# A three-stage pipelined block on one core: a new order inside each step, and the next input's normalise moved to ScalarE

## The chip, the cores and the metric

One core of a Trainium2 chip. The metric is the device time in microseconds (us) of one execution of the whole kernel, as the median of three executions. Five engines work side by side and meet through semaphores: TensorE (PE; its weight loads are PEld), VectorE (DVE), ScalarE (ACT), GpSimd (POOL) and SyncE (SP, whose queue issues most DMAs). Each takes its instructions in the order in which they are written, so an instruction that waits also holds all that stands behind it on its engine.

## The reference, cut to what matters

Eight inputs x[s] of 128 rows by 512 columns pass through four residual blocks, each with a layer norm ahead of it:

```
x = x + tanh(g_xattn[0]) * autocorrelation(layernorm(x), ctx, ctx)
x = x + tanh(g_ffn[0])   * hard_gated_ffn(layernorm(x))
x = x + tanh(g_xattn[1]) * latent_attention(layernorm(x), ctx)
x = x + tanh(g_ffn[1])   * headwise_mlp(layernorm(x))
layernorm(v) = (v - mean(v)) / sqrt(var(v) + 1e-5)
```

The first block finds by Fourier transforms the nine best delays of each channel and mixes delayed copies of the context with softmax weights. The second picks one hidden unit in each block of 32 (a hard choice by the largest value, the first of equals) and sums what the picked units give. The third is 16-head attention over the context, the fourth a small MLP for each head on permuted columns.

## The kernel before, in words

The eight inputs run through a software pipeline of steps t = 0 to 8. In step t the first block (the code's letter a) works on input t, the second (b) on input t-1 and the third (c) on input t-2; the fourth and the rest of input 7 come in a last step. Steps 2 to 7 hold all three letters and are alike; step 1 has a and b, step 8 has b and c. For each engine one function step writes out by hand which piece of which block comes next, and this order is all that schedules the work. A piece waits on counted semaphores for what it reads and for the buffer that it overwrites.

PSUM has eight banks. Banks 0 and 1 serve block a (and the attention scores), 4 to 7 block b, 2 and 3 block c.

The pieces that the change and the prediction touch, in the order of a step:

- ffn_T (PE L779, ACT L535): TensorE turns the normalised input of block b into bank 4; ScalarE copies it out twice (L537, and L539 rounded for the split products); VectorE's transposed_low (L1257) takes the remainder x1T_lo, which hidden waits for.
- context_coefficients (PE L726): two products j = 0, 1 of the transform tables with the context; ScalarE copies them by six instructions (L510).
- gate_1, gate_high, gate_low, gate_2(q): the small gate product (L784), its rounded copy r_s on ScalarE (L541) with its remainder on VectorE (L1173), and four products of r_s with c2 (L793), q = 0 to 3; the first three are 512 wide, the last 256. All go through bank 5, so gate_2(q) waits until VectorE has read the one before (b_eq).
- mask(q) (DVE L1180): five instructions that turn gate_2(q) into a 0/1 mask: a maximum over blocks, an equality, key (L1194, both inputs in SBUF), a second maximum, a second equality eq (L1198, both inputs in SBUF).
- hidden(q), masked_hidden(q), hidden_T(q), hidden_low(q), ffn_out(q): twelve products into bank 6 (L801), times the mask (DVE L1201), turned by TensorE into bank 4 (L812), copied rounded by ScalarE as hT_hi (L546), its remainder hT_lo by VectorE (L1262), and twelve products into bank 7 (L817). The last third of ffn_out waits for hT_lo (L828).
- attention_T, latents, queries, values, keys_low: block c's turn of the normalised x2 (L833), its small products (L838), ScalarE's copies of them kv_s, cq, ckv (L556), the products from cq and kv_s (L852, L848), and VectorE's remainder of kv_s (L1217).
- query_coefficients and corr_products: the transform of xn, the normalised input of block a (L737), and its products with the context's transform (DVE L1117), from which the correlations and then top_nine and top_weights follow.
- weights_T, weight_coefficients, mix_products, mixed: the softmax weights turned, transformed, multiplied (DVE L1157) and mixed (L773), then first_residual with the statistics of its result (L1163).
- statistics and normalise: bn_stats and bn_aggr on VectorE (L1107), two tiny GpSimd instructions for the inverse root (L422), and one VectorE instruction that subtracts the mean and scales (L1113). first_stats and first_normalise do this for the input of block a: in a step t the statistics of input t+1 are VectorE's last but one piece (L1370), and the normalise comes in step t+1 between transposed_low and mask(0) (L1308).
- result_T and result: x3 (n = 0) and its normalised form (n = 1) are turned into banks 2 and 3, copied by ScalarE and sent to HBM by a DMA on ScalarE's queue (L606). Both stand at the end of the step.

In steps 0 and 1 the weights of block b, which come in 17 pieces, are split into a rounded part (ScalarE) and a remainder. GpSimd takes most remainders: one instruction for each piece (L439) that reads two 128x1024 operands in SBUF. It holds pieces 12 to 16 back until mask(2) of step 1 has ended (L464).

The input x[t+1] is loaded by SP after the scores of step t (L398 to L402, L385).

```
pool.wait_ge(*b_sel.upto(0, 3))
split(*range(12, NPIECES))
```

Of the kernel before, what the change touches and what calls it, by code (L numbers as in the profile page):

```python
# [15 lines left out]
P = 128  # L16
# [82 lines left out]
def build(nc, x, ctx_v, ctx_t, gates, c1r, c2r_in, w1_in, w2_in, wq_in, wqk_in, wkv_in, wv_in, up_in, down_in,  # L99
          perm, fwd_in, inv_in, ident_in, desc_in, out, scratch):  # L100
    es = ExitStack()
    with es:
# [16 lines left out]
        neg_half = sb("neg_half", [P, 1])  # L119
        eps = sb("eps", [P, 1])  # L120
        c1 = sb("c1", [P, CT, P])
        c2_s = sb("c2_s", [P, INTER], F32R)
# [13 lines left out]
        vare = sb("vare", [P, 4, 1])  # L136
        rstd = sb("rstd", [P, 4, 1])
        xn = sb("xn", [P, D])
        work = sb("work", [P, 12, D])
# [66 lines left out]
        a_ln = sig("a_ln", 2)  # L206
        a_rstd = sig("a_rstd", 2)
        a_xn = sig("a_xn")
        a_kv = sig("a_kv", 2)
# [208 lines left out]
        def _(pool):  # L418
            pool.dma_start(desc[:], desc_in).then_inc(s_desc.sem, 16)
            pool.wait_ge(s_const, 2)  # L420

            def inverse_root(n, ln, done, s):  # L422

                pool.wait_ge(*ln.upto(s))
                pool.tensor_tensor(vare[:, n, :], mv[:, n, 1:2], eps[:], ALU.add).then_inc(done.sem, 1)  # L425
                pool.wait_ge(*done.upto(s, 1))
                pool.tensor_tensor(rstd[:, n, :], vare[:, n, :], neg_half[:], ALU.pow).then_inc(done.sem, 1)  # L427

            def split(*ns):
# [13 lines left out]
            def step(t, par, a, b, c):  # L443
# [10 lines left out]
                elif a:  # L454
                    if t > 1:
                        inverse_root(0, a_ln, a_rstd, t)
                    else:
                        pool.wait_ge(*a_xn.upto(1))
                        split(7, 8)
                        pool.wait_ge(*b_sel.upto(0, 1))  # L460
                        split(9)
                        pool.wait_ge(*a_nmx.upto(1))
                        split(10, 11)
                        pool.wait_ge(*b_sel.upto(0, 3))  # L464
                        split(*range(12, NPIECES))
                    inverse_root(1, b_ln, b_rstd, t)
                if c:
# [34 lines left out]
        def _(act):  # L502
# [20 lines left out]
            def delay_exps(s):  # L523
# [3 lines left out]
                for n in range(CT):  # L527
                    e = act.activation(e1[:, n, :], corr[:, n, :], ACT.Exp, bias=nmx[:, n:n + 1])
                e.then_inc(a_e1.sem, 1)

            def weights_T(s):
# [92 lines left out]
            def step(t, par, a, b, c):  # L624
                sa, sb_, sc = t, t - 1, t - 2
                if b:
                    ffn_T(sb_)
                if b:
                    gate_high(sb_)
# [52 lines left out]
                if b:  # L682
                    hidden_T(2, sb_)
                if b:
                    hidden_T(3, sb_)
                if c:
                    result(0, sc, not a)
                if not a:
                    gelu(0, 0, 2)
                if c:  # L690
                    result(1, sc, not a)
                if not a:
                    gelu(0, 2, 4)
            def last_step(sc):
# [14 lines left out]
        def _(pe):  # L709
# [15 lines left out]

            def context_coefficients(s):  # L726
                if first(s):
                    pe.wait_ge(s_fwd.sem, 16)
                pe.wait_ge(*s_c.upto(s))
                for j in range(2):  # L730
                    if j == 0:
# [219 lines left out]
            def step(t, par, a, b, c):  # L951
# [6 lines left out]
                if b:  # L958
                    ffn_T(sb_)
                if a and t != 1:  # L960
                    context_coefficients(sa)
                if b:
                    gate_1(sb_)
                if c:
                    attention_T(sc)
                if b:
                    gate_2(0, sb_)
                if c:
                    latents(sc)
                if b:  # L970
                    hidden(0, sb_)
                    gate_2(1, sb_)
# [21 lines left out]
                if b:  # L994
                    hidden_T(1, sb_)
                    gate_2(3, sb_)
                if a:
                    weights_T(sa)
                if b:
                    ffn_out(1, sb_)  # L1000
                if c:
                    probs_T(2, sc)
# [22 lines left out]
                if not a:  # L1025

                    pe.wait_ge(s_wd.sem, 16 * (CT + 1))
                    head_up(0)
                if c:
                    result_T(1, sc)  # L1030
# [65 lines left out]
        def _(dve):  # L1096
            nc.vector.memset(ckv[:], 0.0).then_inc(s_zeros, 1)
            nc.vector.memset(neg_half[:], -0.5).then_inc(s_const, 1)
            nc.vector.memset(eps[:], EPS).then_inc(s_const, 1)
            nc.vector.memset(nine[:], NEG).then_inc(s_const, 1)  # L1100
            nc.vector.memset(cq[:], 0.0).then_inc(s_const, 1)
            for n, carried in enumerate((c_vp, c_s, c_attT, c_x3, c_x3Tp, c_x3T, c_st)):
                nc.vector.memset(mx[:, 0, n:n + 1], 0.0).then_inc(carried.sem, carried.base)
            dve.wait_ge(s_const, 4)
            dve.wait_ge(s_zeros, 1)
# [193 lines left out]
            def step(t, par, a, b, c):  # L1299
# [5 lines left out]
                if b:  # L1305
                    transposed_low(sb_)
                if a and t != 1:
                    first_normalise(sa, par)  # L1308
                if b:
                    mask(0, sb_)  # L1310
                if c:
                    keys_low(sc)
                if b:
                    masked_hidden(0, sb_)
                if a:
# [25 lines left out]
                if b:  # L1341
                    hidden_low(1, sb_)
                    masked_hidden(2, sb_)
                    mask(3, sb_)
                if a:
                    mix_products(0, sa)
# [20 lines left out]
                if b:  # L1367
                    second_residual(sb_, 1 - par)
                if 0 < t < NB - 1:
                    first_stats(t + 1, 1 - par)  # L1370
                if b:
# [92 lines left out]
```

## Time and profile before

| | |
|---|---|
| median of 3 executions | 435.1 us (434.91 to 435.49) |
| the profiled execution's own time | 436.85 us |
| its span, first to last instruction | 435.0 us |
| TensorE's mean granted clock | 0.983 of full speed |
| busy share of PE, DVE, ACT, POOL | 90%, 75%, 49%, 17% |
| one step, steps 3 to 7 | about 44.6 us |

The profile is of one execution. Its time is 1.85 us over its span, and 0.4% over the median. Lines of the timeline give start, length, engine, line of the code, operation and tiles; behind a bracket stands how long the engine was idle before it, and what ended that. Engines pipeline neighbouring instructions, so the next may start some tens of ns before the one before it ends.

### The profile page before, as it was taken

To read this page: it belongs to the slowest core of one execution; us is meant where nothing else is said; L and a number is where in the kernel's file an instruction comes from. 1 tells how busy PE (TensorE), PEld (TensorE's weight loads), DVE (VectorE), ACT (ScalarE), POOL (GpSimd) and SP (SyncE) were. 2 spreads that over 40 slices of the span, in tenths; PEclk is the share of its full clock that TensorE was granted. 3 is DMA by queue.
4 is the path that set the end of the run, shared out by engine and by line. 5 is a ranking of instruction groups with operands and counts; after the bars stand their busy time and mean duration, and the time that the engine had idled before them with its cause. 6 is when DMAs were issued, how large, how long until landed. Compare 5 with 4: busy or idle time off the path is not lost.

```text
span 435.0 us, 7334 instructions
## 1 busy us (share of the span) xinstructions
PE 393.0 (90%) x2643; PEld 280.1 (64%) x2643; DVE 325.5 (75%) x728; ACT 212.6 (49%) x589; POOL 73.6 (17%) x99
## 2 busy tenths in 40 slices
PE   6987979999999899989998999899989898989872
PEld 3435756777678666866786768766876687655441
DVE  3857995998689868986898789978997694645511
ACT  5637331755274616561747163816471445486430
POOL 1276464000110011001100110011000410100333
PEclk9899999999999999999999999999999999999995
DMA  8865300020002000200120011001000580101341
GB/s 275 298 193 192 118 2 25 2 73 2 28 22 73 2 24 26 73 1 14 36 74 0 2 50 62 14 0 50 22 5 27 146 312 0 31 21 38 91 163 48
DMA packets 19107, 28.65 MB, mean 66 GB/s; under 512 B 1664, under 2 KB 10880, under 8 KB 19072
## 3 DMA queue, kind: packets, MB, share of 16 engines
q1 hardware_dynamic: 9552, 17.50, 12.3%
q0 software_dynamic: 1552, 6.42, 4.3%
q10 hardware_dynamic: 7968, 4.26, 3.4%
q8 instruction: 21, 0.34, 0.3%
q14 instruction: 14, 0.11, 0.1%
HBM read 22.02 MB, written 6.29 MB: 65 GB/s over the span
## 4 chain that ended last, share of the span: by engine, by line
PE 45%; DVE 34%; ACT 9%; issue 7%; POOL 3%; DMA 1%; ACTq 0%; DVEq 0%; SPq 0%; POOLq 0%
PE bank L829 9%; PE bank L713 7%; PE bank L776 6%; PE bank L809 6%; DVE nsmax L1227 4%; PE bank L771 3%; DVE eq L1191 2%; DVE work L1122 2%; PE bank L931 2%; PE bank L735 2%; DVE bmax L1189 2%; DVE work L1134 2%; POOL rstd L427 2%; DVE ffn L1206 2%; PE bank L901 2%
## 5 line engine op out<-in xcount | busy, mean ns | idle before, releaser
L587 ACT ACTIVATE probs_all<-bank,nsmax 128x128 f32<-128x128 f32 x128 | 45.1, 390 | 27.0 <-DVE nsmax L1227 27.0
L425 POOL TENSOR_TENSOR vare<-mv,eps 128x1 f32<-128x1 f32 x32 | 6.0, 189 | 297.9 <-DVE mv L1111 297.9
L550 ACT ACTIVATE hT_hi<-bank 128x512 fp32r<-128x512 f32 (+1 forms) x32 | 17.4, 544 | 76.6 <-PE bank L713 76.6
L829 PE MATMUL bank<-w_hi,hT_hi 128*128 128x512 f32 x112 | 35.7, 435 | 1.5 <-ACT hT_hi L550 1.2
L809 PE MATMUL bank<-w_hi,x1T_hi 128*128 128x512 f32 (+1 forms) x128 | 34.1, 388 | 0.8 <-issue 0.5
L829 PE MATMUL bank<-w_hi,hT_lo 128*128 128x512 f32 x112 | 32.1, 402 | 0.9 <-DVE hT_lo L1266 0.3
L809 PE MATMUL bank<-w_hi,x1T_lo 128*128 128x512 f32 (+1 forms) x128 | 31.3, 366 | 0.0
L829 PE MATMUL bank<-w_lo,hT_hi 128*128 128x512 f32 x112 | 31.3, 395 | 0.0
L809 PE MATMUL bank<-w_lo,x1T_hi 128*128 128x512 f32 (+1 forms) x128 | 31.3, 366 | 0.0
L776 PE MATMUL bank<-work,inv 128*128 128x512 f32 x64 | 29.0, 596 | 1.6 <-DVE work L1160 1.6
L713 PE MATMUL bank<-ident,probs_all 128*128 128x128 f32 x192 | 28.0, 274 | 1.7 <-ACT probs_all L587 0.9
L587 ACT ACTIVATION_READ_ACCUMULATOR probs_all<-bank,nsmax 128x1 f32 x128 | 29.3, 229 | 0.0
L713 PEld LDWEIGHTS bank<-ident,probs_all 128*128 128x128 f32 x192 | 22.6, 140 | 7.2 <-ACT probs_all L587 1.4
L1266 DVE TENSOR_TENSOR hT_lo<-bank,hT_hi 128x512 fp32r<-128x512 f32 (+1 forms) x32 | 19.8, 618 | 9.7 <-ACT hT_hi L550 9.6
L809 PEld LDWEIGHTS bank<-w_hi,x1T_hi 128*128 128x128 f32 x128 | 21.1, 188 | 7.6 <-issue 4.8
L829 PEld LDWEIGHTS bank<-w_hi,hT_hi 128*128 128x128 f32 x112 | 19.8, 189 | 9.5 <-issue 4.1
L829 PEld LDWEIGHTS bank<-w_hi,hT_lo 128*128 128x128 f32 x112 | 20.1, 188 | 8.9 <-DVE hT_lo L1266 4.9
L809 PEld LDWEIGHTS bank<-w_lo,x1T_hi 128*128 128x128 f32 x128 | 22.3, 188 | 4.4
L809 PEld LDWEIGHTS bank<-w_hi,x1T_lo 128*128 128x128 f32 x128 | 22.3, 188 | 4.4
L799 PE MATMUL bank<-c_s,r_s 128*128 128x512 f32 (+1 forms) x32 | 13.9, 434 | 12.1 <-DVE eq L1191 8.3
L1160 DVE TENSOR_TENSOR work<-bank,work 128x512 f32<-128x512 f32 x32 | 19.9, 683 | 6.6 <-PE bank L771 6.6
L829 PEld LDWEIGHTS bank<-w_lo,hT_hi 128*128 128x128 f32 x112 | 21.1, 188 | 5.1
(155 smaller groups left out, 880.3 us busy)
## 6 DMA issues: line engine op xcount, KB each, us to landing
probs_all<-in_w SPq DMA_DIRECT2D x8, 512.0 KB, 4.0
scratch<-probs_all ACTq DMA_DIRECT2D x14, 256.0 KB, 2.3
ctx_in<-in_ctx SPq DMA_DIRECT2D x8, 256.0 KB, 3.1
x_and_x<-in_x SPq DMA_DIRECT2D x8, 256.0 KB, 3.8
q_and_va<-in_ctx_t SPq DMA_DIRECT2D x8, 256.0 KB, 2.6
x_and_x2n<-in_w SPq DMA_DIRECT2D x3, 512.0 KB, 5.6
q_and_va<-in_w SPq DMA_DIRECT2D x3, 512.0 KB, 3.7
probs_all<-in_c2r SPq DMA_DIRECT2D x2, 448.0 KB, 7.9
```

Of the source, the lines that this page charges most:

```text
L427: pool.tensor_tensor(rstd[:, n, :], vare[:, n, :], neg_half[:], ALU.pow).then_inc(done.sem, 1)
L550: act.activation(hT_hi[:, 0:n], bank[4][:, 0:n], ACT.Copy).then_inc(b_hT.sem, 1)
L587: e = act.activation(pr[:, k % 2, r, :], score_bank(k, s)[:, r * P:(r + 1) * P], ACT.Exp, bias=nsmax[:, r, k:k + 1], accum_out=sums[:, r, ...
L713: m = pe.transpose(dst[:, k * P:(k + 1) * P], src[:, k * P:(k + 1) * P], ident[:])
L771: pe.matmul(bank[1 - j][:], fwd[:, 2 + j, :], wT, start=True, stop=True).then_inc(a_wf.sem, 1)
L776: m = pe.matmul(bank[1][:], inv[:, 2 + j, :], xo[:, j, :], start=j == 0, stop=j == 3)
L799: pe.matmul(bank[5][:, 0:n], r_s[:], c2_s[:, k0:k0 + n], start=True, stop=True).then_inc(b_int.sem, 1)
L809: m = pe.matmul(bank[6][:, 0:n], x[:, k, :], w[:, k, k0:k0 + n], start=j == 0, stop=j == len(passes) - 1)
L829: m = pe.matmul(bank[7][:], x[:, k * P:(k + 1) * P], w[:, k0 // P + k, :], start=q == 0 and j == 0, stop=q == nq - 1 and j == len(passes) - 1)
L1160: m = dve.tensor_tensor(xo[:, 2 * j + k, :], bank[1 - j][:], kf[:, 2 * j + k, :], ALU.mult)
L1227: dve.tensor_reduce(nsmax[:, :, k], score_bank(k, s)[:].rearrange("p (r t) -> p r t", t=P), AX, ALU.max, negate=True).then_inc(c_max.sem, 1)
L1266: dve.tensor_tensor(hT_lo[:, 0:n], bank[4][:, 0:n], hT_hi[:, 0:n].bitcast(F32), ALU.subtract)\
```

## The change

Nothing is computed otherwise but the normalise of block a's input for steps 2 to 7, which is now x*rstd + shift with shift = -mean*rstd, made by ScalarE (activation Identity with a scale and a bias column) and by two further tiny GpSimd instructions. Besides, pieces change places:

- TensorE: result_T(1) of an input goes from the end of its step to the next step, behind ffn_T (for input 6 it stays at the end of step 8). The second context product goes behind attention_T. hidden(0) goes ahead of latents. gate_2(3) goes from behind hidden_T(1) to behind ffn_out(1).
- ScalarE: result(1) follows result_T(1) to the next step, behind ffn_T's copies. The new normalise stands between hidden_T(2) and hidden_T(3).
- VectorE: masked_hidden(0) goes ahead of keys_low. The statistics of the next input go ahead of the mix products, directly behind mask(3). The normalise of steps 2 to 7 leaves.
- GpSimd: the inverse root for the next input, with the shift, comes first in a step (in step 1 behind the weight pieces).

```diff
+        neg_one = sb("neg_one", [P, 1])
+        shift = sb("shift", [P, 1])
+        a_shift = sig("a_shift", 2, -4)
...
 GpSimd
-            pool.wait_ge(s_const, 2)
+            pool.wait_ge(s_const, 3)
...
+            def first_root(s):
+                inverse_root(0, a_ln, a_rstd, s)
+                pool.tensor_tensor(shift[:], mv[:, 0, 0:1], neg_one[:], ALU.mult).then_inc(a_shift.sem, 1)
+                pool.wait_ge(*a_shift.upto(s, 1))
+                pool.wait_ge(*a_rstd.upto(s))
+                pool.tensor_tensor(shift[:], shift[:], rstd[:, 0, :], ALU.mult).then_inc(a_shift.sem, 1)
...
-                    if t > 1:
-                        inverse_root(0, a_ln, a_rstd, t)
-                    else:
+                    if t == 1:
                         pool.wait_ge(*a_xn.upto(1))
                         split(7, 8)
...
                         split(*range(12, NPIECES))
+                    if t < NB - 1:
+                        first_root(t + 1)
                     inverse_root(1, b_ln, b_rstd, t)
 ScalarE
+            def first_normalise(s, par):
+                act.wait_ge(*a_q.upto(s - 1))
+                act.wait_ge(*a_shift.upto(s))
+                act.activation(xn[:], x_in[par], ACT.Identity, scale=rstd[:, 0, :], bias=shift[:]).then_inc(a_xn.sem, 1)
...
                 if b:
                     ffn_T(sb_)
+                if t >= 3:
+                    result(1, t - 3, False)
                 if b:
                     gate_high(sb_)
...
                     hidden_T(2, sb_)
+                if 0 < t < NB - 1:
+                    first_normalise(t + 1, 1 - par)
                 if b:
                     hidden_T(3, sb_)
                 if c:
                     result(0, sc, not a)
                 if not a:
                     gelu(0, 0, 2)
-                if c:
-                    result(1, sc, not a)
                 if not a:
+                    result(1, sc, True)
                     gelu(0, 2, 4)
 TensorE
                     ffn_T(sb_)
+                if t >= 3:
+                    result_T(1, t - 3)
                 if a and t != 1:
-                    context_coefficients(sa)
+                    context_coefficients(sa, (0,) if c else (0, 1))
                 if b:
                     gate_1(sb_)
                 if c:
                     attention_T(sc)
+                if a and c:
+                    context_coefficients(sa, (1,))
                 if b:
                     gate_2(0, sb_)
+                    hidden(0, sb_)
                 if c:
                     latents(sc)
                 if b:
-                    hidden(0, sb_)
                     gate_2(1, sb_)
                 if a:
                     query_coefficients(sa)
...
                     hidden_T(1, sb_)
-                    gate_2(3, sb_)
                 if a:
                     weights_T(sa)
                 if b:
                     ffn_out(1, sb_)
+                    gate_2(3, sb_)
                 if c:
                     probs_T(2, sc)
...
                     head_up(0)
-                if c:
                     result_T(1, sc)
 VectorE
+            nc.vector.memset(neg_one[:], -1.0).then_inc(s_const, 1)
...
-                if a and t != 1:
-                    first_normalise(sa, par)
+                if t == 0:
+                    first_normalise(0, 0)
                 if b:
                     mask(0, sb_)
+                if b:
+                    masked_hidden(0, sb_)
                 if c:
                     keys_low(sc)
-                if b:
-                    masked_hidden(0, sb_)
                 if a:
                     corr_products(sa)
...
                     mask(3, sb_)
+                if 0 < t < NB - 1:
+                    first_stats(t + 1, 1 - par)
                 if a:
                     mix_products(0, sa)
...
                     second_residual(sb_, 1 - par)
-                if 0 < t < NB - 1:
-                    first_stats(t + 1, 1 - par)
                 if b:
                     third_normalise(sb_)
```

## Rows read from the trace of the kernel before

**Rows 1.** The page's chain of work that ended last, shares by engine.

```profile
PE 45%; DVE 34%; ACT 9%; issue 7%; POOL 3%; DMA 1%; ACTq 0%; DVEq 0%; SPq 0%; POOLq 0%
```

**Rows 2.** The chain in order of time, in steps 4 and 8: start, us, what.

```profile
162.98 1.72 PE bank L735 x4
...
172.34 1.20 DVE work L1122 x2
...
188.80 2.83 PE bank L829 x12
...
345.33 1.00 PE bank L845 x24
346.34 3.00 PE bank L809 x12
```

**Rows 3.** Timeline of TensorE, step 4.

```profile
165.44 0.66 PE L713 MATMUL bank<-ident,x_and_x2n 128*128 128x128 f32 x4
166.58 0.49 PE L799 MATMUL bank<-c_s,r_s 128*128 128x512 f32 x1 [0.48 <-DVE r_s L1177]
...
188.01 0.36 PE L799 MATMUL bank<-c_s,r_s 128*128 128x256 f32 x1 [1.12 <-DVE eq L1191]
```

**Rows 4.** Timeline of VectorE, step 4.

```profile
163.75 0.66 DVE L1109 BATCH_NORM_STATS2 bn<-x_and_x 128x6 f32<-128x512 f32 x1
...
164.84 0.55 DVE L1115 TENSOR_SCALAR x_and_x2n<-x_and_x2n,mv,rstd 128x512 f32<-128x512 f32 x1 [0.21 <-POOL rstd L427]
...
167.17 0.54 DVE L1115 TENSOR_SCALAR xn<-x_and_x,mv,rstd 128x512 f32<-128x512 f32 x1
...
189.69 0.68 DVE L1266 TENSOR_TENSOR hT_lo<-bank,hT_hi 128x512 fp32r<-128x512 f32 x1
...
193.83 2.48 DVE L1160 TENSOR_TENSOR work<-bank,work 128x512 f32<-128x512 f32 x4 [0.84 <-PE bank L771]
```

**Rows 5.** Timeline of ScalarE, end of step 4.

```profile
204.17 0.38 ACT L550 ACTIVATE hT_hi<-bank 128x256 fp32r<-128x256 f32 x1 [7.35 <-PE bank L713]
```

**Rows 6.** Timeline of VectorE, step 1, around mask(3).

```profile
57.31 0.68 DVE L1266 TENSOR_TENSOR hT_lo<-bank,hT_hi 128x512 fp32r<-128x512 f32 x1
...
59.42 0.66 DVE L1194 TENSOR_TENSOR key<-eq,desc 128x256 bf16<-128x256 bf16 x1
...
60.56 2.10 DVE L1198 TENSOR_TENSOR eq<-key,kmax 128x256 bf16<-128x256 bf16 x1
62.58 2.47 DVE L1160 TENSOR_TENSOR work<-bank,work 128x512 f32<-128x512 f32 x4
```

**Rows 7.** Timeline of GpSimd, step 1: remainders of weight pieces.

```profile
57.53 2.40 POOL L439 TENSOR_TENSOR w_lo<-probs_all,w_hi 128x1024 fp32r<-128x1024 f32 x1 [5.57 <-ACT w_hi L622]
60.01 2.37 POOL L439 TENSOR_TENSOR w_lo<-x_and_x2n,w_hi 128x1024 fp32r<-128x1024 f32 x1
62.45 2.44 POOL L439 TENSOR_TENSOR w_lo<-q_and_va,w_hi 128x1024 fp32r<-128x1024 f32 x1
```

**Rows 8.** Timeline of VectorE, step 2: the same two instructions of mask(3).

```profile
102.52 0.29 DVE L1194 TENSOR_TENSOR key<-eq,desc 128x256 bf16<-128x256 bf16 x1
...
103.30 0.42 DVE L1198 TENSOR_TENSOR eq<-key,kmax 128x256 bf16<-128x256 bf16 x1
```

**Rows 9.** Timeline of TensorE, step 1: the mixed product.

```profile
63.91 3.70 PE L776 MATMUL bank<-work,inv 128*128 128x512 f32 x8 [1.09 <-DVE work L1160]
```

**Rows 10.** TensorE by windows: stretch, its length, busy us, granted clock, DMA share, GB/s.

```profile
8.00:12.00 4.00, 2.57 (x11) 0.84 1.03 387
12.00:16.00 4.00, 3.90 (x17) 0.73 1.06 394
```

**Rows 11.** Timeline of all engines, step 8.

```profile
344.18 0.59 DVE L1177 TENSOR_TENSOR r_s<-bank,r_s 32x128 fp32r<-32x128 f32 x2 [0.39 <-ACT r_s L544]
...
347.13 0.27 ACT L564 ACTIVATE cq<-bank 64x128 f32<-64x128 f32 x1
...
349.40 1.05 PE L855 MATMUL bank<-cq,wqk 128*128 128x128 f32 x8
```

More of the change, by code:

```diff
@@ L724, in keep_up, with context_coefficients @@
                     pe.matmul(bank[3][:, 0:src.shape[1]], src[:, 0:P], src[:], start=True, stop=True)
-            def context_coefficients(s):
+            def context_coefficients(s, js=(0, 1)):
                 if first(s):
@@ L729, in context_coefficients @@
                 pe.wait_ge(*s_c.upto(s))
-                for j in range(2):
+                for j in js:
                     if j == 0:
@@ L1103, in _ @@
                 nc.vector.memset(mx[:, 0, n:n + 1], 0.0).then_inc(carried.sem, carried.base)
-            dve.wait_ge(s_const, 4)
+            dve.wait_ge(s_const, 5)
             dve.wait_ge(s_zeros, 1)
```

## The prediction, made before the changed kernel was run

> **What bounds the kernel now.** I read the chain of work that ended last first, then the timelines of TensorE, VectorE and ScalarE over step 4, then steps 1 and 8, where the order meets other neighbours. The chain is held by TensorE and VectorE in turn [rows 1]. In a full step it runs so: ffn_out(3) of the step before ends; VectorE adds the residual, takes the statistics, GpSimd makes the root, VectorE normalises; attention_T can start; from corr_products at 172.34 the chain is VectorE's, without a gap, until hT_lo(1) ends at 190.37 [rows 2, 4]; from there it is TensorE's, whose ffn_out(1) [rows 2] is followed by dense products up to mixed. The next corr_products come 44.6 us later, so a step gains only what this circle gains. What the reader is to see: TensorE's two marked waits in the first two thirds, 0.48 us ahead of gate_2(0) and 1.12 us ahead of gate_2(3) [rows 3], are waits for VectorE, and an order that only moves them doesn't shorten the circle.
>
> My sums are made on the profiled execution, 436.85 us with a span of 435.0; it stands 0.4% above the median of 435.1. A difference in us is carried to the median unchanged. About 0.2% (0.87 us) is what a measurement of this kernel can tell from no change.
>
> **Start of a full step (2 to 7).** Moving result_T(1) and result(1) behind ffn_T lets ScalarE copy x1 earlier and gate_1 start earlier. But attention_T waits for the third normalise (164.84 to 165.39; it starts at 165.44) [rows 3, 4], whose chain from ffn_out(3) the change doesn't touch. So what gate_1 gains TensorE spends waiting: nothing. Before, 1.14 us lay between the starts of attention_T and gate_2(0) [rows 3]. Now the second context product fills that place: the pair took 1.72 us [rows 2], so one is 0.86, and with the turn's 0.44 gate_2(0) comes 1.30 behind attention_T, 0.16 later. The wait of 0.48 us is filled, not saved.
>
> The normalise that leaves VectorE is 0.46 us of its stream [rows 4]. Between gate_2(0) and the query product TensorE issues the same pieces, only hidden(0) and latents change places; latents no longer wait some 0.2 us for their copy. So the query product comes about where it did (-0.1 to +0.1), and corr_products need it. keys_low needs ScalarE's kv_s, which follows latents, now a hidden (some 2.9 us) later; masked_hidden(0) goes ahead so as not to wait behind it. By my sum both conditions are met within 0.1 us of each other, 0.1 us ahead of the old 172.3. VectorE's 0.46 us become a wait. ScalarE pays for the normalise with one instruction of the length of a 512-wide copy, in a stretch where it idled 7.35 us [rows 5]. If that cover were gone, hidden_T(3) behind it would come that much later. The profile has no Identity with two columns; between 0.55 us (VectorE's normalise [rows 4]) and twice that, the cover holds. The Trainium skill (ScalarE: Activation LUTs, What ACT_TABLE_LOAD costs) adds about 93 ns for each column operand, an estimate of 0.8 us for 512 columns where the row has 0.55: by either the step is the same. The four GpSimd instructions start behind statistics that now lie ahead of the mix products; xn is due only in the next step.
>
> **Middle of a full step.** gate_2(3) no longer stands ahead of weights_T and ffn_out(1), so its 1.12 us go. Late next is ffn_out(1) itself: its last third waits for hT_lo(1), which VectorE delivers at 190.37 [rows 4] whatever TensorE does earlier. The eight products ahead of it are done by then in both orders. Then gate_2(3) comes on top, 0.2 us of issue. Against the 0.1 us won above, a step ends 0 to 0.15 us later; I take 0.05. Mask(3) now follows ffn_out(1), 0.9 us later than before. Statistics of 0.66 + 0.18 us [rows 4] follow; the 0.84 us that VectorE waited ahead of the mix products [rows 4] take up about one of the two, so these start 0.7 us later, at 194.5. Mixed at 197.68 still has both halves. If that cover (about 0.6 us) were gone, each step would pay the rest. x[t+1] is loaded behind the scores of the same step, well ahead of its statistics, and SP's queue is not reordered. Six steps: +0.3 us, bounds -0.6 and +0.9.
>
> **Step 1.** Here the same move costs real time, because GpSimd is splitting weights. Before, the two instructions of mask(3) that read two SBUF operands took 0.66 and 2.10 us [rows 6]; in step 2 the same took 0.29 and 0.42 [rows 8]. In both slow cases a GpSimd piece was already running, and each ended 0.15 to 0.28 us after that piece had ended (59.93, 62.38) [rows 6, 7]. Now hT_lo(1) ends at 57.99 as before, the last four products of ffn_out(1) take a third of 2.83 us [rows 2], to 58.97, gate_2(3) is there 0.36 us later [rows 3], and two 256-wide instructions of 0.42 [rows 8] bring key to 60.25. The piece that began at 60.01 runs until 62.38. So key ends at about 62.5, the maximum at 63.0, and eq meets the next piece (62.45 to 64.89): it ends at 65.15. The statistics, now behind it, end at 66.0, and the mix products start at 65.95 where they started at 62.58 [rows 6]: mixed starts at 67.25 instead of 63.91 [rows 9]. TensorE already waited 1.09 us there, so all of +3.3 us is on the path. Lower bound: by the bare lengths of rows 8 key, maximum, eq and statistics would end at 62.3, which is -0.3; with one block instead of two, +1.6. I take +3.3, as rows 6 show the block for these very instructions.
>
> By the Trainium skill (SBUF — State Buffer, Who interferes with whom) a VectorE instruction with two SBUF inputs and a GpSimd instruction that reads SBUF exclude each other, and the one issued first keeps the port for its whole length. By that rule step 1 pays +3.3, by the lengths of rows 8 -0.3; rows 6 and 7 agree with the rule.
>
> TensorE is then idle for about 4.4 us. In the stretch from 8 to 12 us TensorE worked 2.57 of 4 us, and its granted clock fell from 2.4 to 1.2 GHz: a mean of 0.84 there and of 0.73 in the next 4 us [rows 10], which is 0.16 x 4 + 0.27 x 4 = 1.7 us of lost work. The idle stretch of step 1 is emptier than that one. I take +1.7 us, in the mixed product (3.70 us [rows 9]) and after it; bounds 0 and 3.
>
> **Step 8** has no query product. gate_2(0) no longer waits 0.39 us for r_s [rows 11], and hidden(0) starts about when latents did, at 345.2. With 3.00 and 1.00 us [rows 2] latents end at 349.2. ScalarE's cq ended 1.07 us after latents (347.40 against 346.33 [rows 2, 11]), so queries start at 350.2 instead of 349.40 [rows 11]: +0.75. gate_2(3), which lay in a wait there, adds 0.2. Together +0.9; bounds 0 and 1.2. The extra memset lies under the first loads.
>
> **Sum:** 3.3 + 1.7 + 0.3 + 0.9 = 6.2 us, so 435.1 becomes 441.3 (the profiled execution 443.0, by the same difference).
>
> **The rivals.**
> *The block without the clock.* The granted clock holds through step 1: 4.5 us, 439.6. For it: the gap of 1.09 us there was followed by a mixed product of the usual 3.70 us [rows 9]. Against it: that gap is a quarter of the new one, and rows 10. 13%.
> *One block instead of two.* eq slips in ahead of the next piece: step 1 costs 1.6, and the clock holds: 2.8 us, 437.9. Against it: eq at 60.56 did not slip in. 12%.
> *No block in step 1.* The pieces run at other times than rows 7: -0.3 + 0.3 + 0.9, 436.0, no change by my bound. 6%.
> *Both waits are really saved.* The 0.48 and the 1.12 us go from each of six steps: -9.6, with the other terms -3.4, so 431.7, faster. Its place is hT_lo(1): it decides if that comes 1.1 us earlier against ffn_out(3), which needs corr_products at 171.2. For it: VectorE is on the chain and loses an instruction. Against it: the query product is TensorE's, and nothing ahead of it is shorter. 9%.
> *More than the sum:* the mix products become late in each full step, or the clock costs its upper bound: 444 or more. 5%.
>
> **How the numbers follow.** The forecast has 55%. The range 436.8 to 443.6 takes in the one-block case below and the bounds of clock and full steps above. Faster 0.09 is the saved-waits case, same 0.06 the no-block case, slower 0.85 the rest.
>
> **What would show it.** Right: in step 1 mask(3)'s key and eq last over 2 us each, mixed starts over 3 us later, and the granted clock dips to 1.2 GHz behind it; full steps keep 44.6 us, with TensorE waiting ahead of attention_T and inside ffn_out(1) instead of ahead of the gates; queries of step 8 wait for cq. Wrong: corr_products nearer to ffn_out(3) by over 0.3 us, steps shorter than 44.4 us, or key and eq at 0.3 and 0.4 us in step 1.

## The result, and the profile after

The changed kernel takes 442.8 us (median of four executions, 441.33 to 442.95) where the kernel before takes 435.0 in the same comparison (434.58 to 435.49): a ratio of 1.016, interval 1.014 to 1.0185. It is slower, by 7.8 us between the medians; the forecast was 441.3 and slower. The profiled execution took 442.95 us. Its page, with the chain's shares that answer to [rows 1]:

```profile
span 441.2 us, 7365 instructions
...
PEclk9999997999999999999999999999999999999997
...
PE 42%; DVE 40%; issue 7%; ACT 5%; POOL 4%; DMA 1%; ACTq 0%; DVEq 0%; POOLq 0%
```

VectorE's share of the chain rose by six points and TensorE's fell by three. Apart from the last slice, one has a low granted clock, the seventh (66 to 77 us), just behind step 1's long wait. I first lined the two traces up at fixed points and subtracted; this shows in which stretch the time went:

| stretch | change, us |
|---|---|
| start of the program to hT_lo(1) of step 1 (57.31, now 56.34) | -1.0 |
| from there to the start of mixed in step 1 (6.60, now 9.79) | +3.2 |
| length of mixed in step 1 (3.70, now 6.16) | +2.5 |
| step 2, up to its mixed | +0.3 |
| steps 3 to 7 (five times 44.61, now 44.91) | +1.5 |
| mixed of step 7 to the products of probabilities and values in step 8 (L901, now L920: 36.89, now 38.19) | +1.3 |
| the rest (66.77, now 65.20) | -1.6 |

The sum is +6.2, the difference of the spans. The last line, and 0.6 of the 1.0 us in the first, are no gain of the change: the profiled execution of before had two falls of the clock outside the changed stretches, one in its first step [rows 10], ahead of mixed of step 0 (at 24.77, now 24.16), and one at the end (0.88 from 420 to 425 us, 0.50 from 425 to 430, with TensorE at work). The profiled execution after lacks the first, and its last fall comes behind TensorE's last product (1.00 up to 435 us). The other 0.4 us of the first line do come with the change: from mixed of step 0 to hT_lo(1) of step 1 lie 32.5 us in the kernel before and in experiment 8, and 32.2 in the changed kernel, with the clock at 1.00 in all three. At the end of step 0 VectorE now waits 0.29 us for a GpSimd root, where it was 0.68; which part of the change brings that stays open. So the five lines between the first and the last cost 8.8 us, the change as a whole 8.4; between the medians lie 7.8.

**Step 1.** VectorE after, the rows that answer to [rows 6]:

```profile
56.34 0.68 DVE L1289 TENSOR_TENSOR hT_lo<-bank,hT_hi 128x512 fp32r<-128x512 f32 x1
...
59.35 2.17 DVE L1217 TENSOR_TENSOR key<-eq,desc 128x256 bf16<-128x256 bf16 x1
...
62.01 2.07 DVE L1221 TENSOR_TENSOR eq<-key,kmax 128x256 bf16<-128x256 bf16 x1
64.00 0.68 DVE L1132 BATCH_NORM_STATS2 bn<-x_and_x 128x6 f32<-128x512 f32 x1
...
64.82 2.45 DVE L1183 TENSOR_TENSOR work<-bank,work 128x512 f32<-128x512 f32 x4
```

GpSimd's weight pieces beside them, which answer to [rows 7]:

```profile
59.00 2.37 POOL L450 TENSOR_TENSOR w_lo<-x_and_x2n,w_hi 128x1024 fp32r<-128x1024 f32 x1
61.45 2.35 POOL L450 TENSOR_TENSOR w_lo<-q_and_va,w_hi 128x1024 fp32r<-128x1024 f32 x1
```

Read the ends. The first piece ends at 61.37 and key at 61.52; the second at 63.80 and eq at 64.08. Both instructions with two SBUF inputs were issued while a piece ran, and ended 0.15 and 0.28 us behind it, as in [rows 6, 7]. TensorE meanwhile, with what answers to [rows 9]:

```profile
66.13 6.16 PE L795 MATMUL bank<-work,inv 128*128 128x512 f32 x8 [4.16 <-DVE work L1183]
71.73 1.50 PE L848 MATMUL bank<-w_hi,hT_hi 128*128 128x512 f32 x4
```

And its windows (stretch, length, busy us, granted clock, DMA share, GB/s):

```profile
62.00:64.00 2.00, 0.00 (x0) 1.00 0.00 0
64.00:65.00 1.00, 0.00 (x0) 0.65 0.14 47
...
70.00:71.00 1.00, 1.00 (x2) 0.50 0.00 0
71.00:72.00 1.00, 1.00 (x4) 0.94 0.00 0
```

TensorE stood idle from about 62 to 66.1. Its granted clock fell from 2.4 to 1.2 GHz while it was idle and came back only at 71, so the whole mixed product ran at the lower level.

**A full step.** TensorE in step 4, the rows that answer to [rows 3]:

```profile
170.69 0.66 PE L732 MATMUL bank<-ident,x_and_x2n 128*128 128x128 f32 x4 [0.72 <-DVE x_and_x2n L1138]
...
171.65 0.79 PE L818 MATMUL bank<-c_s,r_s 128*128 128x512 f32 x1
172.28 1.10 PE L828 MATMUL bank<-w_hi,x1T_hi 128*128 128x512 f32 x4
...
176.18 0.51 PE L818 MATMUL bank<-c_s,r_s 128*128 128x512 f32 x1
176.52 1.02 PE L759 MATMUL bank<-xn,fwd 128*128 128x512 f32 x2
...
195.83 1.20 PE L848 MATMUL bank<-w_hi,hT_lo 128*128 128x512 f32 x4 [0.58 <-DVE hT_lo L1289]
196.87 0.28 PE L818 MATMUL bank<-c_s,r_s 128*128 128x256 f32 x1
```

Both old waits are gone from in front of gate_2(0) and gate_2(3), and two new ones stand elsewhere: ahead of attention_T for the third normalise, and in the last third of ffn_out(1) for hT_lo(1). VectorE in the same step, answering to [rows 4]:

```profile
170.09 0.55 DVE L1138 TENSOR_SCALAR x_and_x2n<-x_and_x2n,mv,rstd 128x512 f32<-128x512 f32 x1 [1.01 <-POOL rstd L430]
...
172.48 0.69 DVE L1212 TENSOR_REDUCE bmax<-bank 128x16 f32<-128x512 f32 x1 [0.49 <-PE bank L818]
...
177.05 0.58 DVE L1243 TENSOR_TENSOR kv_s<-ckv,kv_s 32x128 fp32r<-32x128 f32 x2 [0.52 <-ACT kv_s L578]
177.66 1.29 DVE L1145 TENSOR_TENSOR work<-bank,work 128x512 f32<-128x512 f32 x2
```

The normalise that left VectorE came back as waits: 0.49 ahead of mask(0) and 0.52 ahead of keys_low. The statistics that left the place ahead of the third normalise left a hole: before, VectorE waited 0.21 us there for GpSimd's root [rows 4], now 1.01.

**Step 8.** The queries (bank<-cq,wqk) wait for cq, as the prediction had it; hidden(0), the first line, waits for x1T_lo:

```profile
351.77 1.17 PE L828 MATMUL bank<-w_hi,x1T_hi 128*128 128x512 f32 x4 [0.32 <-DVE x1T_lo L1282]
...
356.93 1.16 PE L874 MATMUL bank<-cq,wqk 128*128 128x128 f32 x8 [0.68 <-ACT cq L580]
```

### The profile page after: what moved, and what is told of

Its sections match the earlier page's. It is cut to its first block, busy times and chain, and to the rows that moved or that the text cites. A ratio compares the mean times of both kernels' runs of the same rounds, so it can differ in the third digit from the quotient of the medians.

```text
span 441.2 us, 7365 instructions
## 1 busy us (share of the span) xinstructions
PE 396.0 (90%) x2643; PEld 278.7 (63%) x2643; DVE 325.4 (74%) x723; ACT 216.1 (49%) x595; POOL 74.6 (17%) x111
## 4 chain that ended last, share of the span: by engine, by line
PE 42%; DVE 40%; issue 7%; ACT 5%; POOL 4%; DMA 1%; ACTq 0%; DVEq 0%; POOLq 0%
PE bank L828 9%; PE bank L848 6%; PE bank L795 6%; PE bank L732 5%; DVE nsmax L1250 4%; PE bank L790 3%; DVE hT_lo L1289 3%; POOL rstd L430 3%; DVE bn L1132 2%; DVE work L1145 2%; DVE eq L1214 2%; DVE kmax L1219 2%; DVE bmax L1212 2%; PE bank L950 2%; DVE work L1157 2%
## 5 line engine op out<-in xcount | busy, mean ns | idle before, releaser
L795 PE MATMUL bank<-work,inv 128*128 128x512 f32 x64 | 31.5, 638 | 4.7 <-DVE work L1183 4.7
L1212 DVE TENSOR_REDUCE bmax<-bank 128x16 f32<-128x512 f32 (+1 forms) x32 | 19.8, 620 | 10.6 <-PE bank L818 10.6
L610 ACT ACTIVATE probs_all<-bank 128x512 f32<-128x512 f32 x28 | 16.0, 596 | 17.3 <-PE bank L732 17.3
L795 PEld LDWEIGHTS bank<-work,inv 128*128 128x128 f32 x64 | 12.5, 205 | 18.7 <-issue 12.8
```

The source lines that it names most:

```text
L610: act.activation(prT[:, k, :], score_bank(k, s)[:], ACT.Copy).then_inc(c_pT.sem, 1)
L795: m = pe.matmul(bank[1][:], inv[:, 2 + j, :], xo[:, j, :], start=j == 0, stop=j == 3)
L1212: dve.tensor_reduce(bmax[:, 0:nb], blocks(bank[5][:, 0:n]), AX, ALU.max).then_inc(b_bmax.sem, 1)
```

## The experiments

The theory: step 1 pays for gate_2(3)'s new place because mask(3) then meets GpSimd's pieces (block) and TensorE's long wait costs clock; full steps and step 8 pay the rest; the normalise on ScalarE pays nothing. The rivals are named in each expectation. Diffs are against the changed kernel, unless said otherwise. Each ratio is to the kernel before, timed on the same chip.

**1. gate_2(3) back to its old place in step 1 alone.**

```diff
                     hidden_T(1, sb_)
+                    if t == 1:
+                        gate_2(3, sb_)
...
                     ffn_out(1, sb_)
-                    gate_2(3, sb_)
+                    if t > 1:
+                        gate_2(3, sb_)
```

> The changed kernel with gate_2(3) put back ahead of weights_T in step 1 alone. Theory (in step 1 the later mask(3) meets two GpSimd pieces, 3.2 us, and the idle TensorE then loses its clock, 2.5 us): key and eq go back to about 0.66 and 2.1 us with only eq's block inside the path, the mix products start 0.9 us later than in the kernel before (the statistics), the granted clock holds, and the time falls by 4.8 us from 442.8 to about 438. Rival (the loss lies in the six full steps, where the statistics delay the mix products): under 1 us of change, about 442.

Measured: 439.4 us, ratio 1.0093 (1.0064 to 1.0121). key and eq took 0.65 and 2.10 us, as before the change. But the statistics of 0.84 us still lie ahead of the mix products, TensorE's wait became 1.88 instead of 1.09 us, and in this execution the clock fell all the same. The mixed product, and the window in which it starts:

```profile
63.27 5.40 PE L795 MATMUL bank<-work,inv 128*128 128x512 f32 x8 [1.88 <-DVE work L1186]
```

```profile
63.00:64.00 1.00, 0.73 (x2) 0.89 0.00 0
64.00:65.00 1.00, 1.00 (x3) 0.50 0.27 63
```

So the block is confirmed and the clock missed: I had expected it to hold.

**2. The pieces held until mask(3) has ended.** GpSimd does piece 12, waits for mask(3), then goes on.

```diff
-                        split(*range(12, NPIECES))
+                        split(12)
+                        pool.wait_ge(*b_sel.upto(0, 4))
+                        split(*range(13, NPIECES))
```

> The changed kernel with GpSimd's weight pieces 13 to 16 held back until mask(3) of step 1 has ended. Theory (GpSimd's running pieces block key and eq): key and eq last 0.29 and 0.42 us, mixed starts within 0.5 us of the kernel before, mixed takes 3.5 to 3.7 us, and the time falls by 5.7 us to about 437. Rival (gate_2(3) behind ffn_out(1) is late by itself, whatever GpSimd does): mixed still starts over 2.5 us late and the time stays at 442 or more, as the held pieces come later too.

Measured: 439.35 us, ratio 1.0103 (1.0070 to 1.0136). With no piece running, VectorE's two instructions have the lengths of [rows 8]:

```profile
58.38 0.29 DVE L1219 TENSOR_TENSOR key<-eq,desc 128x256 bf16<-128x256 bf16 x1
...
59.15 0.42 DVE L1223 TENSOR_TENSOR eq<-key,kmax 128x256 bf16<-128x256 bf16 x1
```

The mixed product comes early and at full clock, but a later product waits:

```profile
61.63 3.70 PE L797 MATMUL bank<-work,inv 128*128 128x512 f32 x8 [0.62 <-DVE work L1185]
...
71.00 0.70 PE L850 MATMUL bank<-w_hi,hT_hi 128*128 128x512 f32 x2 [2.65 <-ACT hT_hi L568]
```

ScalarE shows why:

```profile
69.78 0.81 ACT L547 ACTIVATE xn<-x_and_x,shift,rstd 128x512 f32<-128x512 f32 x1 [11.29 <-POOL shift L438]
70.50 0.36 ACT L568 ACTIVATE hT_hi<-bank 128x256 fp32r<-128x256 f32 x1
```

The new normalise waits for GpSimd's shift, which now comes behind late pieces; hT_hi(3), which needs nothing of it, stands behind it on ScalarE. Mixed starts 6.26 us behind hT_lo(1), where it was 6.60 in the kernel before and 9.79 in the changed one. So the block is the cause of the 3.2 us: taken away here, and brought into the kernel before in experiment 8. The total missed by 2 us through a wait that the experiment itself made.

**3. The same, with the normalise of step 1 behind hidden_T(3) on ScalarE.**

```diff
-                if 0 < t < NB - 1:
+                if 1 < t < NB - 1:
                     first_normalise(t + 1, 1 - par)
                 if b:
                     hidden_T(3, sb_)
+                if t == 1:
+                    first_normalise(t + 1, 1 - par)
```

> The run with pieces 13 to 16 held back, with ScalarE's normalise of step 1 moved behind hidden_T(3). Theory (there hT_hi(3) stood on ScalarE behind a normalise that waited for GpSimd's shift, and TensorE lost 2.0 us for it): hT_hi(3) no longer waits 2.65 us, the time falls from 439.35 by about 2 to 437.3. Rival (the held pieces are late for ffn_out(2) and ffn_out(3) themselves): TensorE waits as long as before, and the time stays at 439.

Measured: 437.85 us, ratio 1.0081 (1.0052 to 1.0109). The wait for hT_hi(3) fell from 2.65 to 0.56 us, but hT_lo(3) is now late, because VectorE's second normalise ahead of it also waits for a GpSimd root behind the pieces. TensorE, then VectorE:

```profile
71.72 0.72 PE L852 MATMUL bank<-w_hi,hT_lo 128*128 128x512 f32 x2 [1.40 <-DVE hT_lo L1293]
```

```profile
70.78 0.55 DVE L1142 TENSOR_SCALAR ffn<-x_and_x,mv,rstd 128x512 f32<-128x512 f32 x1 [3.48 <-POOL rstd L430]
```

**4. TensorE kept busy in step 1's wait**, by 18 products whose result nobody reads.

```diff
+                if t == 1:
+                    keep_up(18, desc)
```

> The changed kernel with 18 products without use (128x512, bf16, into bank 3) ahead of mixed in step 1, about 4 us at the full clock. Theory (the idle TensorE loses its clock): mixed starts when it does now, but the granted clock stays at 1.0 and mixed takes 3.5 to 3.7 us instead of 6.16: 2.4 us less, about 440.4. Rival (mixed is long because its operands come late or are contended): mixed stays near 6 us and the time near 442.8.

Measured: 440.8 us, ratio 1.0134 (1.0099 to 1.0169). key and eq stay at 2.17 and 2.07 us, and mixed starts 9.79 us after hT_lo(1), as in the changed kernel; only its length is back:

```profile
62.30 4.06 PE L743 MATMUL bank<-desc 128*128 128x512 bf16 x18
66.62 3.70 PE L795 MATMUL bank<-work,inv 128*128 128x512 f32 x8 [0.27 <-DVE work L1185]
```

So the two terms of step 1 come apart: the block, and the clock behind it (2.46 us of this one product).

**5. The normalise back on VectorE, no shift.**

```diff
-                pool.tensor_tensor(shift[:], mv[:, 0, 0:1], neg_one[:], ALU.mult).then_inc(a_shift.sem, 1)
...
-                    first_normalise(t + 1, 1 - par)
...
-                if t == 0:
-                    first_normalise(0, 0)
+                if a and t != 1:
+                    first_normalise(sa, par)
```

> The changed kernel with the normalise of steps 2 to 7 back on VectorE between transposed_low and mask(0), and without GpSimd's two shift instructions; the order is else as changed. Theory (VectorE's 0.46 us had become a wait ahead of mask(0), 0.49 us in the full steps): the time stays within 0.6 us of the changed kernel, steps stay at 44.9 us. Rival (the normalise's move gives its length back in each of six steps, and something else eats it): six times 0.46, 2.8 us slower, about 445.6.

Measured: 442.97 us, ratio 1.0187 (1.0155 to 1.0219), steps of 44.92 us. The move to ScalarE gains nothing and costs nothing that can be measured.

**6. latents ahead of hidden(0), keys_low ahead of masked_hidden(0), in all steps.**

```diff
-                    hidden(0, sb_)
                 if c:
                     latents(sc)
                 if b:
+                    hidden(0, sb_)
                     gate_2(1, sb_)
...
-                if b:
-                    masked_hidden(0, sb_)
                 if c:
                     keys_low(sc)
+                if b:
+                    masked_hidden(0, sb_)
```

> The changed kernel with latents ahead of hidden(0) again on TensorE, and keys_low ahead of masked_hidden(0) on VectorE, in all steps. Theory (in step 8 queries wait for cq because latents lie behind hidden(0) with no query product to cover it; in full steps TensorE issues the same sum of pieces up to the query product): queries in step 8 come about 0.8 us earlier against mixed of step 7, full steps stay within 0.15 us of 44.91: 0.8 to 1.5 us faster, about 441.6. Rival (the swap is what costs the full steps their 0.30 us): steps return to 44.6 us as well, 2.5 us faster, about 440.3.

Measured: 441.03 us, ratio 1.0161 (1.0124 to 1.0198). The ratio can't be told from the changed kernel's; the traces tell more: from mixed(7) to the queries of step 8 there are 17.99 us instead of 19.12, without the wait for cq, and a full step takes 44.83 instead of 44.91.

**7. gate_2(3) back in all steps** (behind hidden_T(1), ahead of weights_T, as before the change).

```diff
                     hidden_T(1, sb_)
+                    gate_2(3, sb_)
...
                     ffn_out(1, sb_)
-                    gate_2(3, sb_)
```

> The changed kernel with gate_2(3) back ahead of weights_T in all steps. Theory (half of the 0.30 us of a full step is gate_2(3) issued behind a late ffn_out(1), the other half corr_products that come 0.15 us later): against the run with gate_2(3) back in step 1 alone (439.4) steps shrink from 44.9 to 44.75 us, 1 us less, about 438.4. Rival 1 (all of it is gate_2(3)): steps of 44.6, 437.6. Rival 2 (none of it): steps of 44.9, 439.4.

Measured: 439.44 us, ratio 1.0098 (1.0070 to 1.0125); mixed in step 1 was again 5.40 us long. Steps take 44.78 us (223.90 in five), against 44.91 in experiment 1, which differs in the full steps alone. That is the issue of gate_2(3) on the path: in the trace after, it starts at 196.87 and the next product at 196.99, 0.12 us. The totals of the two can't be told apart.

**8. The kernel before, with only gate_2(3) moved** (diff against the kernel before).

```diff
                     hidden_T(1, sb_)
-                    gate_2(3, sb_)
...
                     ffn_out(1, sb_)
+                    gate_2(3, sb_)
```

> The kernel before with one part of the change alone: gate_2(3) behind ffn_out(1). Theory (this part brings the step-1 loss and half of the loss of a full step): mask(3)'s key and eq of step 1 last over 2 us each, mixed starts 2.3 us late (no statistics ahead of it here), the granted clock falls and mixed takes 5 to 6 us, full steps take 44.7 us: 5 us slower than before, about 440.5. Rival (it needs the statistics ahead of the mix products to hurt): within 1 us of the kernel before.

Measured: 440.19 us, ratio 1.0123 (1.0106 to 1.0139). One moved line makes most of the loss, 5.0 of 7.8 us. The block is there (key 2.19, eq 2.07 us; mixed starts 9.01 us behind hT_lo(1) instead of 6.60), and steps take 44.70. But in the profiled execution, itself at 437.79 us, the clock held through a wait of 3.38 us; TensorE's row, and its windows:

```profile
65.11 3.70 PE L776 MATMUL bank<-work,inv 128*128 128x512 f32 x8 [3.38 <-DVE work L1160]
```

```profile
62.00:64.00 2.00, 0.00 (x0) 1.00 0.00 0
64.00:65.00 1.00, 0.00 (x0) 1.00 0.39 57
65.00:66.00 1.00, 0.89 (x2) 1.00 0.53 205
```

Two of the six executions were at 436.9 and 437.8 us, with a mean granted clock of 0.997 and 0.992, four at 440.2 to 440.9, with 0.981 to 0.986. So the longer ones lost more clock. That fits a fall here in some executions and not in others, but a mean over a whole execution does not show the place; only the profile does.

**9. The second context product ahead of attention_T.**

```diff
-                if c:
-                    attention_T(sc)
                 if a and c:
                     context_coefficients(sa, (1,))
+                if c:
+                    attention_T(sc)
```

> The changed kernel with the second context product ahead of attention_T, in the place where TensorE now waits 0.7 us for the third normalise. Theory (a full step is a circle, and what is gained ahead of corr_products comes through whole): corr_products come 0.35 us earlier against ffn_out(3), steps shrink by 0.3 to 0.4 us to about 44.55, the whole by 2 us to about 440.8. Rival (the middle of the step is bound by VectorE alone, or gate_2(0) stays bound by gate_low): steps stay at 44.9 and the time at 442.8.

Measured: 442.36 us, ratio 1.0166 (1.0134 to 1.0198), steps of 44.84 us where I had expected some 0.35 less. gate_2(0) does come earlier, but hidden(0) then waits for x1T_lo:

```profile
172.24 1.18 PE L828 MATMUL bank<-w_hi,x1T_hi 128*128 128x512 f32 x4 [0.32 <-DVE x1T_lo L1282]
```

VectorE makes x1T_lo behind the third normalise and r_s. The next bound is VectorE's order.

**10. The repairs together:** experiment 9, gate_2(3) between weights_T and ffn_out(1), the statistics back behind the mix products, latents ahead of hidden(0) in step 8 alone.

```diff
...
                     gate_2(0, sb_)
-                    hidden(0, sb_)
+                    if a:
+                        hidden(0, sb_)
                 if c:
                     latents(sc)
                 if b:
+                    if not a:
+                        hidden(0, sb_)
                     gate_2(1, sb_)
...
                 if a:
                     weights_T(sa)
                 if b:
-                    ffn_out(1, sb_)
                     gate_2(3, sb_)
+                    ffn_out(1, sb_)
...
-                if 0 < t < NB - 1:
-                    first_stats(t + 1, 1 - par)
                 if a:
                     mix_products(0, sa)
                 if a:
                     mix_products(1, sa)
+                if 0 < t < NB - 1:
+                    first_stats(t + 1, 1 - par)
```

> The changed kernel with four places taken back or moved on: the second context product ahead of attention_T; gate_2(3) behind weights_T but ahead of ffn_out(1); the next input's statistics behind the mix products; latents ahead of hidden(0) in step 8 alone. Theory: step 1 costs no more than in the kernel before, full steps take 44.3 us (0.35 us from corr_products), step 8 is no longer than before: 2 us under the kernel before, about 433. Rival (gains ahead of corr_products do not come through): steps of 44.6, no difference from the kernel before, 435.

Measured: 435.87 us, ratio 1.0012 (0.9996 to 1.0028): the same as the kernel before, not faster as expected. Step 1 is clean (mixed 3.70 us), but steps take 44.70, and hidden(0) still waits 0.32 us for x1T_lo.

**11. The same, with VectorE's transposed_low in the hole ahead of the third normalise** (diff against experiment 10).

```diff
-                if b:
-                    transposed_low(sb_)
...
                     second_residual(sb_, 1 - par)
+                if a:
+                    transposed_low(sa)
                 if b:
                     third_normalise(sb_)
```

> The combined version with transposed_low moved on VectorE ahead of the third normalise, into the 1.0 us in which VectorE waits there for GpSimd's root. Theory (hidden(0) is bound by x1T_lo, which VectorE makes behind the third normalise and gate_low, so nothing that TensorE reorders ahead of it can come through): hidden(0) starts 0.6 us earlier against ffn_out(3), corr_products 0.6 us earlier, steps shrink from 44.70 to about 44.1, the whole by 3.6 us to about 432.2. Rival (keys_low, bound by ScalarE's context copies, or the query product holds corr_products): steps stay above 44.5, 435.

Measured: 431.37 us (430.94 to 432.23), ratio 0.9918 (0.9903 to 0.9933): faster than the kernel before by 0.8%, and by 2.6% than the changed one by the medians (431.37 to 442.8). Steps take 44.17 us. VectorE in step 4, then TensorE:

```profile
160.66 0.66 DVE L1285 TENSOR_TENSOR x1T_lo<-bank,x1T_hi 128x512 fp32r<-128x512 f32 x1
161.75 0.55 DVE L1141 TENSOR_SCALAR x_and_x2n<-x_and_x2n,mv,rstd 128x512 f32<-128x512 f32 x1 [0.43 <-POOL rstd L430]
...
168.70 1.29 DVE L1148 TENSOR_TENSOR work<-bank,work 128x512 f32<-128x512 f32 x2
```

```profile
163.31 1.10 PE L828 MATMUL bank<-w_hi,x1T_hi 128*128 128x512 f32 x4
```

hidden(0) no longer waits, and corr_products come 9.85 us after the first product behind ffn_out(3), where it was 10.32 in the kernel before and 10.47 in the changed one.

## Why the prediction was right, and where it was wrong

**The block in step 1** was right in place, cause and size: +3.3 foreseen, +3.2 measured. The Trainium skill (SBUF — State Buffer, Who interferes with whom) has a VectorE instruction with two SBUF inputs and a GpSimd instruction that reads SBUF exclude each other; the runs agree, 2.17 and 2.07 us beside a running piece, 0.29 and 0.42 without one in experiment 2. The rivals of one block and of none, and with them 437.9 and 436.0, fall.

**The clock** was right in kind, its term too small: 1.7 taken, 2.46 measured in the mixed product alone, inside the bounds of 0 and 3. The stretch of [rows 10] was partly busy; here the fall came in an empty one and lasted through the whole product. Experiments 1, 4 and 8 show the term apart from the block. Experiment 8 shows besides that the rival in which the block costs no clock does happen in an execution of a kernel close to this one, and that such a term isn't the same in each execution.

**The full steps** are the step that failed. The forecast was that the query product "comes about where it did", that corr_products are ready 0.1 us ahead, and that a step ends "0 to 0.15 us later"; I took 0.05 for each of six, with an upper bound of 0.9 together. Measured was 0.30 each, 1.8 together, outside that bound, and the sign "full steps keep 44.6 us" did not come. The forecast had set a gate_2(0) 0.16 us later against "latents no longer wait some 0.2 us for their copy". Neither is in the trace. In step 4 gate_2(0) starts 0.96 us behind attention_T, where it was 1.14, and the product behind it (hidden(0), before it latents) 1.59 us behind attention_T, where it was 1.57. Latents of before start at 167.01, as gate_2(0) ends, so there was no wait to save. What the forecast lacked comes at the end of this stretch, where latents now stand directly ahead of gate_2(1). The kernel before in step 4, answering to the lines at 176.18 and 176.52 above:

```profile
170.91 0.39 PE L799 MATMUL bank<-c_s,r_s 128*128 128x512 f32 x1
171.14 1.02 PE L740 MATMUL bank<-xn,fwd 128*128 128x512 f32 x2
```

From gate_2(1) to the query product it is 0.34 us instead of 0.23, and 0.24 with latents ahead of hidden(0) again (experiment 6). Corr_products then have two conditions that end together, the query product at 177.54 and keys_low at 177.63, which adds 0.03. Measured from mixed of the step before, the query product starts 18.35 us later (18.20 before) and corr_products 19.49 (19.32), which is 0.17 us. gate_2(3) behind ffn_out(1) adds 0.12: from the end of hT_lo(1) to mixed there are 7.31 us instead of 7.19 as a mean of steps 3 to 7, and 7.19 again in experiment 7. The two make the 0.30. Why TensorE needs 0.11 us more from gate_2(1) on behind latents is not shown.

**Both waits "filled, not saved"** was right: the normalise that left VectorE is worth nothing (experiment 5), and the rival at 431.7 falls for this change. It named hT_lo(1)'s coming earlier as its place. Experiment 11 shows what it lacked: that comes about when x1T_lo, which hidden(0) needs, leaves the path, not when the normalise does.

**Step 8** was right in its cause and a little too small: 0.9 foreseen, 1.3 measured, just above the bound of 1.2. The queries come 1.06 us later instead of 0.75. Some 0.1 of that is a slip in the sum, as 345.2 + 3.00 + 1.00 + 1.07 gives 350.27 and so +0.87; hidden(0) began 0.1 us later than I put it, and latents and cq followed. The rest of the step gave 0.24 where 0.2 stood for gate_2(3). Experiment 6 takes the 1.1 us back.

**The normalise on ScalarE.** The estimate by the Trainium skill (ScalarE: Activation LUTs, What ACT_TABLE_LOAD costs) was 0.8 us; experiment 2 shows 0.81 us for this instruction, so there the page was nearer than the row of 0.55 that I set beside it. The cover held: in step 4 ScalarE still idles 6.71 us behind it, where it was 7.35 [rows 5].

**The sum.** The forecast difference of 6.2 us equals that of the two profiled spans by luck. Its terms were 2.6 us too small together (8.8 measured). Against that stand 0.4 us gained at the end of step 0, which it did not have, and 2.2 us of clock falls in the profiled execution of before, outside the change. Between the medians the forecast was 1.5 us short. They lie 7.8 apart and not 8.4. That fits falls of the clock in other executions of before too: in experiments 6, 7, 9 and 10 these go from 434.05 us at a mean granted clock of 0.996 to 436.67 at 0.985.

Left open: what decides whether the clock falls in a given execution, and how often it does in this place of the changed kernel, of which one profile was seen. Three of its four executions have that profile's mean granted clock of 0.987; the fastest, 441.33 us, has 0.991.

## What to carry to other kernels

An order change that costs little where a stage is steady can be dear in the one step that has a different neighbour: look through the first and the last steps with the trace open, above all for VectorE instructions with two SBUF inputs that would slide beside a long GpSimd piece. When work is taken off an engine on the path, ask which hole it leaves and what could move into it: here a normalise taken away gained nothing, and one piece of 0.66 us put into the wait for GpSimd's root gained 0.5 us in each step. And before a wait is counted as saved, find its row.

## What was not expected of the hardware

- The granted clock fell behind a wait of 1.88 us in experiment 1 and held through one of 3.38 us in the profiled execution of experiment 8, in the same place of the program.
- Falls outside the change come and go with the execution: the profiled execution of experiment 4 had one in the first step (0.82 in its window from 8 to 12 us), as the kernel before had [rows 10]; the changed kernel's, with the same work there, had none (1.00).
